# Attention block of 32 tiles: a new opening order, and attention's scratch round trip on ScalarE's queue

## The edit

The first 13 steps are written out as an opening of their own. Context tiles come first and the first eight tiles are turned in pairs; the projections of a group are made in the order k, v, q, each as soon as its own inputs are there. GpSimd makes the spreads of four tiles in one chain, and `xn` has four buffers. All zero fills go to GpSimd and VectorE. The opening does the projections of tiles 0 to 7 and the turns of tiles 0 to 11, the work that steps 0 to 12 did before; from step 13 on the step loop runs as before. The ternary work on the last weight is spread over steps 14 to 17. `write_attn` and `read_attn` of a group are now both issued by ScalarE in the first step after the group's last value stage: the write after the turn's first split, the read at the step's end. In the kernel before the write stood at the end of the step that came before this one, and the read at this step's start, on SyncE's queue. The lags of the stages stay as they are. The loads of x run 2 tiles ahead (4 before), and x has 26 slots (27 before).

```diff
-AHEAD = 4
+FIRST = LAG["score"]
+
+AHEAD = 2
 C_AHEAD = 2
-SLOTS = 27
+SLOTS = 26
...
+        KINDS = ((wk_t, 1.0, KC, True), (wv_t, 1.0, KC, False), (wq_t, q_scale, 0, True))
+
+
+
+        PAIRS = (("c", 0), ("c", 2), ("x", 0), ("x", 2), ("c", 4), ("c", 6), ("x", 4), ("x", 6))
+
+        def pair_bank(j):
+            return p_score if j % 2 else p_tr
 
...
 
-            def write_attn(g):
-                sp.wait_ge(attn_turned, GROUP * (g + 1))
-                sp.dma_start(attn_dram[g, :, :], attn_t[:, g % 2, :, :].rearrange("p i r -> p (i r)")
-                             ).then_inc(attn_written, 16)
-
-            def read_attn(g):
-                sp.wait_ge(attn_written, 16 * (g + 1))
-                if g >= 2:
-                    sp.wait_ge(out_done, GROUP * (g - 1))
-                for c in range(KC):
-                    sp.dma_start(attn_in[:, g % 2, c, :].rearrange("p (k r) -> p k r", r=R),
-                                 chunk_rows(attn_dram, g, c)).then_inc(attn_loaded[g % 2], 16)
-
...
-                a = s - LAG["value"]
-                if a >= GROUP and a % GROUP == 0 and a // GROUP <= NG:
-                    read_attn(a // GROUP - 1)
...
-                if n >= GROUP and n % GROUP == 0 and n // GROUP <= NG:
+                if n >= 3 * GROUP and n % GROUP == 0 and n // GROUP <= NG:
                     read_v(n // GROUP - 1)
-                if 0 <= a < NT and a % GROUP == GROUP - 1:
-                    write_attn(a // GROUP)
-
-            load_x(0)
+                    read_q(n // GROUP - 1)
+
+            load_c(1)
             load_weight(0)
+            load_c(3)
             load_x(1)
-            load_x(2)
-            load_c(2)
             load_x(3)
-            load_c(3)
-            load_biases()
-            for s in range(STEPS + 1):
+            load_weight(1)
+            load_weight(2)
+            load_bias(0)
+            for t in range(4, 8):
+                load_x(t)
+            load_c(4)
+            load_c(5)
+            load_bias(1)
+            load_bias(2)
+            load_c(6)
+            load_c(7)
+            load_weight(3)
+            load_weight(4)
+            load_gates()
+            for t in range(8, 12):
+                load_x(t)
+            read_k(0)
+            load_c(8)
+            load_c(9)
+            load_c(10)
+            load_c(11)
+            read_v(0)
+            read_q(0)
+            for t in range(12, FIRST + AHEAD):
+                load_x(t)
+            read_k(1)
+            load_c(12)
+            load_c(13)
+            load_c(14)
+            read_v(1)
+            read_q(1)
+            for s in range(FIRST, STEPS + 1):
                 step(s)
...
+            def spreads1(t, n):
+                i = t % 8
+                pool.wait_ge(mv1_done, t + n)
+                nc.gpsimd.tensor_scalar(var1[:, i:i + n], mv1[:, i:i + n, 1], LN_EPS, None, ALU.add
+                                        ).then_inc(var1_done, n)
+                pool.wait_ge(var1_done, t + n)
+                nc.gpsimd.tensor_tensor(rstd1[:, i:i + n], var1[:, i:i + n], neg_half[:, 0:n], ALU.pow
+                                        ).then_inc(rstd1_done, n)
+                pool.wait_ge(rstd1_done, t + n)
+                if n == 1:
+                    nc.gpsimd.tensor_scalar(base1[:, i:i + 1], mv1[:, i, 0:1], rstd1[:, i:i + 1], -1.0, ALU.mult,
+                                            ALU.mult).then_inc(base1_done, 1)
+                else:
+                    nc.gpsimd.tensor_tensor(mr1[:, i:i + n], mv1[:, i:i + n, 0], rstd1[:, i:i + n], ALU.mult
+                                            ).then_inc(mr1_done, n)
+                    pool.wait_ge(mr1_done, t + n)
+                    nc.gpsimd.tensor_scalar(base1[:, i:i + n], mr1[:, i:i + n], -1.0, None, ALU.mult
+                                            ).then_inc(base1_done, n)
...
-            for s in range(STEPS):
+
+            fill_k(0, 0)
+            fill_k(0, 1)
+            fill_q(0)
+            fill_q(1)
+            spreads1(0, 4)
+            for t in range(4):
+                normal1(t)
+            fill_k(1, 0)
+            order_wo()
+            spreads1(4, 4)
+            for t in range(4, 8):
+                normal1(t)
+            fill_k(1, 1)
+            spreads1(8, 4)
+            for t in range(8, 12):
+                normal1(t)
+            fill_v(1, 0)
+            fill_v(1, 1)
+            spreads1(12, 1)
+            normal1(12)
+            for s in range(FIRST, STEPS):
                 step(s)
...
+            def write_attn(g):
+                act.wait_ge(attn_turned, GROUP * (g + 1))
+                act.dma_start(attn_dram[g, :, :], attn_t[:, g % 2, :, :].rearrange("p i r -> p (i r)")
+                             ).then_inc(attn_written, 16)
+
+            def read_attn(g):
+                act.wait_ge(attn_written, 16 * (g + 1))
+                if g >= 2:
+                    act.wait_ge(out_done, GROUP * (g - 1))
+                for c in range(KC):
+                    act.dma_start(attn_in[:, g % 2, c, :].rearrange("p (k r) -> p k r", r=R),
+                                 chunk_rows(attn_dram, g, c)).then_inc(attn_loaded[g % 2], 16)
+
...
+                    tile_hi(t)
+
+                a = s - LAG["value"]
+                hop = a // GROUP - 1 if a >= GROUP and a % GROUP == 0 and a // GROUP <= NG else None
+                if hop is not None:
+                    write_attn(hop)
...
                 for c in chunks:
                     keep_chunk(n // GROUP, c)
-                if s == 7:
-                    weights_of()
-                if s == 11:
-                    fill_k(1, 1)
-
-            load_c(0)
-            load_weight(1)
-            load_c(1)
-            load_weight(2)
-            act.wait_ge(dve_const, 1)
-            fill_k(0, 0)
-            for s in range(STEPS):
+                if hop is not None:
+                    read_attn(hop)
+
+            for t in (0, 2):
+                load_c(t)
+            for t in (0, 2):
+                load_x(t)
+            act.wait_ge(ones_ready, 1)
+            act.activation(scal[:, 7:8], ones_f[:, 0:1], ACT.Copy).then_inc(warmed, 1)
+            pair_hi(0)
+            weight_hi(0)
+            pair_hi(1)
+            weight_hi(1)
+            keep_chunk(0, 0)
+            weight_hi(2)
+            keep_chunk(0, 1)
+            pair_hi(2)
+            pair_hi(3)
+            keep_chunk(0, 2)
+            keep_chunk(0, 3)
+            pair_hi(4)
+            keep_chunk(0, 4)
+            pair_hi(5)
+            keep_chunk(0, 5)
+            keep_chunk(1, 0)
+            pair_hi(6)
+            keep_chunk(1, 1)
+            pair_hi(7)
+            keep_chunk(1, 2)
+            weights_of()
+            keep_chunk(1, 3)
+            tile_hi(8)
+            keep_chunk(1, 4)
+            tile_hi(9)
+            keep_chunk(1, 5)
+            tile_hi(10)
+            gates_of()
+            tile_hi(11)
+            for s in range(FIRST, STEPS):
                 step(s)
...
+            dve.memset(ones_f[:, :], 1.0).then_inc(ones_ready, 1)
             fill_v(0, 0)
-            for s in range(STEPS + 1):
+            fill_v(0, 1)
+            pair_lo(0)
+            weight_lo(0)
+            pair_lo(1)
+            statistics1(0, 4)
+            weight_lo(1)
+            statistics1(4, 4)
+            weight_lo(2)
+            scale_q_bias()
+            pair_lo(2)
+            pair_lo(3)
+            masks()
+            ones_v(0)
+            pair_lo(4)
+            pair_lo(5)
+            statistics1(8, 4)
+            pair_lo(6)
+            pair_lo(7)
+            for t in range(8, OPENED):
+                tile_lo(t)
+            statistics1(OPENED, 1)
+            ones_v(1)
+            for s in range(FIRST, STEPS + 1):
                 step(s)
...
+                if g >= 2:
+                    if c == 0:
+                        pe.wait_ge(xc_lo, GROUP * (g + 1))
+                elif c % KC == 0:
+                    pe.wait_ge(xc_lo, (c_turns if c < 2 * KC else turns)(GROUP * g + 3))
...
+            def turn_pair(j):
+                what, t = PAIRS[j]
+                if j == 0:
+                    pe.wait_ge(const_ready, 4)
+                if j >= 2:
+                    pe.wait_ge(xc_lo, j - 1)
+                for u in range(t, t + 2):
+                    if what == "x":
+                        pe.wait_ge(xn_ready, u + 1)
+                        src = xn[:, u % 4, :]
+                    else:
+                        pe.wait_ge(c_loaded[u % 4], 16 * (u // 4 + 1))
+                        src = c_in[:, u % 4, :]
+                    for kc in range(KC):
+                        o = (u - t) * KC * L + kc * L
+                        last = pe.transpose(pair_bank(j)[:, o:o + L], src[:, kc * P:kc * P + P], ident[:, :])
+                last.then_inc(xc_turned, 1)
...
-            for s in range(STEPS):
+
+            turn_pair(0)
+            turn_weight(0)
```

(163 more changed lines are left out.)

275 lines of the change are left out of this document (100 added, 175 removed).

## What the kernel has to compute

```python
# x, ctx: (32, 128, 256); 16 heads of 16; four tiles of 128 rows make one group
x = x + tanh(g_xattn) * attention(layernorm(x), ctx, ctx, wq, wk, wv, wo)
w = clip(round(wf / mean(abs(wf))), -1, 1) * mean(abs(wf))
x = x + tanh(g_ffn) * einsum('bsi,oi->bso', layernorm(x), w)

def attention(query, key, value, ...):
    q, k, v = (t @ w.T + b for ...)                     # (32, 128, 16, 16)
    weights = softmax(einsum('bhid,bhjd->bhij', q, k) / 4)
    return einsum('bhij,bhjd->bhid', weights, v).reshape(B, Lq, 256) @ wo.T + bo
```

## Where the time went without the edit

| what | value |
|---|---|
| time, median of 3 (range) | 270.11 us (269.56 to 270.19) |
| profiled execution, own time / span | 268.36 us / 266.5 us |
| TensorE busy | 227.9 us, 86% of the span |
| VectorE, ScalarE, GpSimd busy | 66%, 37%, 50% |
| output projection (line 762) waiting for the read of the attention result | 13.4 us in 3 waits |
| turn (line 752) waiting for the normalized tile | 11.8 us in 5 waits (and 3.2 us in 2 waits) |
| attention result: write, issue to landing, median | 4.2 us |
| attention result: read, issue to landing, median | 3.3 us |
| queue shares of 16 DMA engines: q1, q10 | 45.0%, 22.9% |

### Its profile

One profiled execution on the slowest core, in us unless ns is written; L12 is line 12 of the kernel. 1 busy time (PEld: TensorE's weight loads), 2 busy tenths in 40 slices (PEclk: granted clock), 3 DMA queues, 4 the chain that ended last, 5 costly groups with the idle time before them and its releaser, 6 DMA issues.

```text
span 266.5 us, 7563 instructions
## 1 busy us (share of the span) xinstructions
PE 227.9 (86%) x2870; PEld 187.5 (70%) x2870; DVE 176.0 (66%) x448; ACT 97.3 (37%) x186; POOL 133.9 (50%) x302
## 2 busy tenths in 40 slices
PE   0588677999994999999999999999999279998573
PEld 0376565778873788888888888888887167875451
DVE  4556598447744586688668777755678338887372
ACT  4346235554541234433443434433333012231111
POOL 6665636633440555555555655453343324546482
PEclk9999689999999799999999999999999959999797
DMA  6578959895989298968897887779595330612411
GB/s 219 139 262 207 239 134 308 213 281 128 252 246 239 66 252 232 242 185 222 239 254 189 153 246 193 173 154 259 130 220 145 117 91 25 185 37 98 119 61 59
DMA packets 89060, 48.09 MB, mean 180 GB/s; under 512 B 71232, under 2 KB 84928, under 8 KB 89024
## 3 DMA queue, kind: packets, MB, share of 16 engines
q1 hardware_dynamic: 38272, 34.23, 45.0%
q10 hardware_dynamic: 50752, 13.37, 22.9%
HBM read 26.61 MB, written 20.97 MB: 179 GB/s over the span
## 4 chain that ended last, share of the span: by engine, by line
PE 66%; DMA 13%; DVE 8%; POOL 5%; issue 4%; ACT 2%; SPq 1%; ACTq 0%; POOLq 0%; DVEq 0%
PE p_proj L718 20%; PE p_score L666 11%; PE p_value L698 10%; PE p_out L762 8%; DMA scratch_attn<-attn_t 5%; PE p_ffn L780 5%; PE p_tr L752 4%; DMA attn_in<-scratch_attn 4%; PE p_tx L738 4%; PE p_tx L681 3%; DVE v_z L495 2%; DMA scratch_v<-nat 2%; DMA x_all<-in_x 2%; POOL ln_c L343 2%; ACT x_t L447 1%
## 5 line engine op out<-in xcount | busy, mean ns | idle before, releaser
L341 POOL TENSOR_SCALAR ln_c<-mv 128x1 f32<-128x1 f32 x64 | 14.5, 226 | 108.5 <-DVE mv L616 74.7
L473 ACT ACTIVATE probs_t<-p_tx,half_bias 128x256 f32<-128x256 f32 x64 | 26.9, 473 | 62.5 <-PE p_tx L681 62.5
L762 PE MATMUL p_out<-wo_t,attn_in 128*128 128x256 f32 x128 | 36.0, 406 | 13.4 <-DMA attn_in<-scratch_attn 13.4
L343 POOL TENSOR_TENSOR ln_c<-ln_c,neg_half 128x1 f32<-128x1 f32 x64 | 36.3, 568 | 5.3
L438 ACT ACTIVATE nat<-p_proj,bias_col 128x512 f32<-128x512 f32 x48 | 33.6, 700 | 14.4 <-PE p_proj L718 8.2
L666 PE MATMUL p_score<-k_z,q_z 128*32 128x64 f32 x1024 | 37.0, 297 | 0.0
L698 PE MATMUL p_value<-v_z,probs_t 128*32 128x68 f32 x1024 | 36.5, 295 | 0.4 <-ACT probs_t L473 0.4
L762 PEld LDWEIGHTS p_out<-wo_t,attn_in 128*128 128x128 f32 x128 | 22.9, 200 | 16.4 <-DMA attn_in<-scratch_attn 14.2
L447 ACT ACTIVATE x_t<-p_tx 128x256 fp32r<-128x256 f32 x32 | 12.3, 383 | 59.5 <-PE p_tx L738 59.5
L666 PEld LDWEIGHTS p_score<-k_z,q_z 128*32 128x32 f32 x1024 | 28.5, 143 | 5.6 <-issue 2.7
L698 PEld LDWEIGHTS p_value<-v_z,probs_t 128*32 128x32 f32 x1024 | 30.4, 126 | 1.1 <-ACT probs_t L473 0.6
(11 more groups left out here) (83 smaller groups left out, 354.4 us busy)
## 6 DMA issues: line engine op xcount, KB each, us to landing
x_all<-in_x SPq DMA_DIRECT2D x32, 128.0 KB, 3.2
scratch_q<-nat ACTq DMA_DIRECT2D x16, 256.0 KB, 4.2
scratch_k<-nat ACTq DMA_DIRECT2D x16, 256.0 KB, 3.3
q_z<-scratch_q SPq DMA_DIRECT2D x16, 256.0 KB, 4.6
scratch_v<-nat ACTq DMA_DIRECT2D x16, 256.0 KB, 4.1
k_z<-scratch_k SPq DMA_DIRECT2D x64, 64.0 KB, 3.8
v_z<-scratch_v SPq DMA_DIRECT2D x32, 128.0 KB, 2.7
scratch_attn<-attn_t SPq DMA_DIRECT2D x8, 512.0 KB, 4.2
```

What stands on the lines that cost most here:

```text
L343: nc.gpsimd.tensor_tensor(c[:, 1:2], c[:, 0:1], neg_half[:, :], ALU.pow).then_inc(chain, 1)
L473: act.activation(probs_t[:, e % 2, :, half, :], p_turn.rearrange("p (k i) -> p k i", i=HEADS), ACT.Exp, bias=half_bias[:, half:half + 1]). ...
L762: last = pe.matmul(p_out[:, 0:D], attn_in[:, g % 2, kc, q * P:q * P + P], wo_t[:, kc * D:(kc + 1) * D], start=(kc == 0), stop=(kc == KC - 1))
```

## Expected

TensorE was taken to bound the middle, with DMA engines bounding most of the opening, where TensorE starves. Opening -8, first wait -1, middle groups +8.5 and last groups +5.5 made +5, or 275 us, taken as 274; range 261 to 281.

## On the chip

The kernel now needs 8.7% more time.

The changed kernel takes 292.91 us (median of 4 runs, 292.09 to 294.91) against 269.84 us: a ratio of 1.087, 95% interval 1.081 to 1.093. The profiled execution's span grew from 266.5 to 291.6 us, by 25.1 us.

The account below looks back on a forecast made before the run.

Parts of the forecast that it names:

- the sum: Whole kernel: -8 - 1 + 8.5 + 5.5 = +5 us, or 275 us, taken as 274.
- The opening and the first group: Before the first output product: 8 us of gain from the new opening, and the first group's wait shrinks by 1 us.
- the 10 that the bytes gave: Opening: 10.4 MB before the first score take 39 us at 268 GB/s against 49.
- The four groups in the middle: Attention result lands near 140.5 us, TensorE wants it near 138.4: 2.1 us of stall for four groups, 8.5 us.
- The last three groups: End of the kernel: one group gains or loses nothing, one loses about 4 us, the last 1.5.
- The other side: ScalarE's own queue moves the result in time for most groups; opening's 8 to 9 us left, 262 us; faster: 0.34.

## Afterwards

### Why the prediction was wrong

The prediction was 274 us, slower with a chance of 0.60, between 261 and 281 us. The kernel was slower, at 292.91 us against 269.84, and outside the range. The late result of the middle groups was foreseen; its price in the sum, 8.5 us, was far too small, for two reasons: the read's duration was taken from the old place, and the clock was left out.

The main cause of the outcome is the late place of attention's write and read. With both put back in their old places on SyncE's queue, and the new opening kept, the kernel took 258.0 us; with only this move made in the kernel before, it took 298.5 us. The write now waits in ScalarE's order for the next step's turn, and the read for that step's two chunks. So the result is there only after TensorE has asked for it: 33.7 us in 8 waits, against 9.1 us in 3 with the old place. A lower clock after each wait adds to it. With the late write kept and the read ahead of the chunk writes, all on SyncE's queue, the kernel took 271.6 us, so the read's place, with those writes behind it, is the larger part.

- The opening and the first group: forecast as 8 us of gain and 1 us from a shorter wait of the first group. Until the first output product the traces show 8.15 us, and the opening alone measured 0.962 of the time before, 10 us. The scores from the second to the seventh, the last ahead of that product, came 9.3 to 9.4 us earlier (53.83 to 44.44), near the 10 that the bytes gave, but the first group's wait grew from 3.86 to 5.03 us where it was to shrink by 1. The sum of this step held because one part gained more and the other less than forecast, which is luck.
- The four groups in the middle: forecast as 2.1 us of stall each, 8.5 us. This is the step that failed. The starts of their output products show 27.3 us, 5.6 to 7.7 us each. In the third group the write began at 131.07 us (forecast 131.8) and TensorE was ready at 138.22 (forecast 138.4), but the result came with the end of a wait of 4.82 us, at 143.0 us, where the sum had 140.3 to 140.5. That these moments compare one to one is chance: the forecast took them from the timeline before without its own gain, and by then the 8.15 us of lead had been spent, 5.6 us up to the second group and 2.4 us in slower products behind it.
  - Of these 2.7 us, 0.7 is the read's start, 136.72 us against 136.0 in the sum (131.8 + 4.2): the write had landed 4.4 us after its start, but the read stood behind two chunk writes and started 5.65 us after it. The other 2 us are its duration: I took 1 + 3.3 us of issue and flight from the kernel before, where the read goes out ahead of the chunk writes, and it took 6.3 us behind them. With the read sent as soon as the write had landed and the chunk writes behind it, from the same late write and all on SyncE's queue, the kernel took 271.6 us instead of 290.4, and that group waited for 0.33 us. That the chunk writes alone make the read slow is not shown: with the read ahead of them on ScalarE's queue it still took 5.46 us in this group.
  - The other part is the clock, which the sum left out altogether. After the wait the granted clock was 0.50 for 5 us, where the same products run at 1.00 without one: 2.08 us instead of 0.87 for the output product and 2.56 instead of 1.39 for the chunk behind it, 2.4 us in these two. With 8.64 us of matrix products added before each of the eight waits, so that TensorE never stood still there, the waits and the clock together gave back 48.4 us of the 69.1 added; 33.7 us of that are the waits and 14.7 us the clock. The Trainium skill, page "TensorE: Matmul & The Clock Gate", section "HAM oscillation — how this bites in real kernels", describes this pattern, in which a wait for a transfer leaves the next products with a cold array; the trace agrees, 1.00 before the wait and 0.50 after it.
  - Four times 2.1 + 2.7 + 2.4 us, the numbers of this one group, makes 28.8 us, against 27.3 measured.
- The last three groups: forecast as 0, 4 and 1.5 us; measured as 0.3, 2.9 and 2.2. The sum held, 5.5 against 5.3 us, the second and third by misses of 1.1 and 0.7 us that offset each other.
- The other side was that ScalarE's own queue, free of SyncE's loads, would bring the result in time. It did not: at the same late moments SyncE's queue took 290.4 us and ScalarE's 292.9. The Trainium skill, page "DMA: Bandwidth & Descriptors", section "Queues, rings and completion order", says that the two queues are rings on the same 16 DMA engines and no engines of their own; the run agrees as far as it goes, since a read on SyncE's queue, with the chunk writes on ScalarE's, was still 5.48 us in flight.

A second count comes near the same. Between the new opening with the old place and the changed kernel the spans differ by 34.4 us (291.6 - 257.2), TensorE's waits for the read by 24.6 us (33.7 - 9.1), and its busy time for the same products by 11.0 us (239.8 - 228.8), 35.6 us together.

What stays open: in the kernel before, the same move cost 31.3 us of span (297.8 - 266.5), 3 us less than with the new opening; the runs of that kernel spread by 2 us and its ratio is known to 0.012 either way, so the difference is not clear of noise. And with write and read on ScalarE's queue at an earlier place the kernel took 272.7 us, 14.7 us more than with SyncE's old place. Part of that may be the queue; the moments were later too, and nothing was run that separates them.

### What to carry to other kernels

A pair of dependent transfers is priced by where each half is issued and by what is in flight then; a duration from another place in the step is not its duration here. If a stage of an engine that never idles consumes the result, put the write straight behind its producer and the read ahead of the step's bulk writes. Look at what the issuing engine does before it comes to them: at the same late moments the two queues differed by 2.5 us at most here, but ScalarE's order let write and read go out only later than SyncE's had. To a stall of a TensorE that was fully busy add what the clock takes afterwards; in the middle groups here that was about half of the stall itself.

### What the runs showed of the hardware

- Groups are counted from 0 here. The read of 512 KB in two transfers took 3.3 to 3.5 us in flight in many places. Right behind two writes of 256 KB it took 5.2 to 5.7 us in groups 1 to 3, on either queue, but 4.1 to 4.4 in group 4; in the kernel before with the round trip moved, 4.8 to 5.2. Issued ahead of such writes it took 3.2 to 5.5 us.
- Issuing it took 1.0 to 1.3 us on SyncE's queue, once 1.8. On ScalarE's, right behind two chunk writes, it took 2.9 us in groups 1 and 2 and 1.7 in groups 3 and 4, and ScalarE did nothing else in that time; ahead of the chunk writes it took 1.0 us there in group 2.
- A matrix product of 4-byte floats with 256 columns shows as two records of 0.216 us at full clock.
- After waits of 0.2 to 1.6 us, in the run with the read ahead of the chunk writes, the clock stayed at 1.00; after one of 4.82 us in the changed kernel it was 0.50 for 5 us.
- In between it went either way. At the earlier place on ScalarE's queue, after waits of 1.9, 2.7 and 3.2 us, the first output product still ran at or near full speed (1.13 to 1.21 us for its four records), and the clock averaged 0.62 to 0.66 over the 4.4 to 5 us from its start; after one of 2.2 us in the same run it stayed at 1.00. So the length of the wait alone did not settle it.
